# Local attention of a six-layer stack: 64 packed key slots per query in place of 128

## What was changed

Scores are kept only for 64 key slots per query. The 128 queries are cut into three windows, `(first query, queries, first key)`, and each window's product is made on its own columns of the array, two heads on the two row halves. TensorE first writes the mask (bf16, through an identity) into both score banks, and the products accumulate on it. One VectorE reduction per bank gives the maxima of eight heads; the exponentials read PSUM. Two heads' probabilities fit one 128x128 transpose. The product with v is made on quarters of the array, and since its rows now hold key slots and not keys, four DMAs per sequence write shifted copies of v. There are five stages in place of four; one copy of v and one of the transposed probabilities are on VectorE.

```diff
+    SL = 64
+    WIN = ((0, 64, 0), (64, 32, 32), (96, 32, 64))
...
+            def shift_values(l):
+                with sp.Fori(0, B // 2) as j:
+                    for side in range(2):
+                        it = sp.snap(l * B + j * 2 + side)
+                        sp.wait_ge(v_done[0], it + 1)
+                        sp.wait_ge(v_done[1], it + 1)
+                        sp.dma_start(vw[0:64, side, 1, :, :], v[64:128, side, 0, :, :]).then_inc(vw_done[side], 16)
+                        sp.dma_start(vw[0:64, side, 0, :, :], v[32:96, side, 0, :, :]).then_inc(vw_done[side], 16)
+                        sp.dma_start(vw[64:128, side, 0, :, :], v[32:96, side, 1, :, :]).then_inc(vw_done[side], 16)
+                        sp.dma_start(vw[64:128, side, 1, :, :], v[0:64, side, 1, :, :]).then_inc(vw_done[side], 16)
...
-            def scores(q, i):
-                for k in range(HG):
-                    for side in range(2):
-                        r = slice(64 * side, 64 * side + 64)
-                        last = mm(SC[side][:, k * 128:(k + 1) * 128], qT[r, 4 * i + k, :], kT[r, 4 * i + k, :])
+            def scores(q):
+                for i in range(2):
+                    pe.wait_ge(qT_done[i], q.it + 1)
+                    pe.wait_ge(kT_done[i], q.it + 1)
+                    if later(q):
+                        pe.wait_ge(exp_done[i], q.it)
+                for side in range(2):
+                    mm(SC[side][:, :], ident_b[:, :], mask[:, :].unsqueeze(1).to_broadcast([128, 8, SL]), group=False)
+                for p in range(8):
+                    for a, n, b in WIN:
+                        for side in range(2):
+                            r = slice(64 * side, 64 * side + 64)
+                            last = mm(SC[side][a:a + n, p * SL:(p + 1) * SL], qT[r, p, a:a + n], kT[r, p, b:b + SL], start=False, group=False)
+                last.then_inc(score_done, 1)
+            def transpose_prob(q, i):
+                for k in range(HG):
+                    last = nc.tensor.transpose(PT[:, k * 128:(k + 1) * 128], prob[:, i, 2 * k:2 * k + 2, :].rearrange("p a b -> p (a b)"), ident[:, :])
...
-            def times_v(q, i):
-                for k in range(HG):
-                    for side in range(2):
-                        last = mm(OB[64 * side:64 * side + 64, k * 128:(k + 1) * 128], v[:, q.par, 8 * i + 2 * k + side, :],
-                                  probT[:, 2 * i + side, k, :])
+            def times_v(q):
+                mm(OB[:, 0:SL], ident_b[:, :], mask[:, :])
+                for k in range(4):
+                    for w, (a, n, _) in enumerate(WIN):
+                        for t in range(2):
+                            for side in range(2):
+                                last = mm((OB, PT)[t][64 * side:64 * side + 64, k * 128 + a:k * 128 + a + n], values(q.par, t, 2 * k + side, w),
+                                          probT[64 * t:64 * t + 64, 4 * side + k, a:a + n])
+                last.then_inc(av_done, 1)
...
-            def exps(q, g):
-                for k in range(HG):
-                    last = nc.scalar.activation(prob[:, g, k, :], prob[:, g, k, :], ACT.Exp, bias=nmax[:, g, k:k + 1], scale=-1.0,
+            def exps(q, i):
+                for p in range(8):
+                    last = nc.scalar.activation(prob[:, i, p, :], SC[i][:, p * SL:(p + 1) * SL], ACT.Exp, bias=nbias[:, i, p:p + 1],
+                                                scale=rnorm[:, q.par, 2 * p + i:2 * p + i + 1], accum_out=lsum[:, i, p:p + 1])
...
-            def group_max(q, g):
-                for k, h in enumerate(heads(g)):
-                    last = nc.vector.tensor_tensor_reduce(prob[:, g, k, :], SC[g % 2][:, k * 128:(k + 1) * 128], maskf[:, :],
-                                                          rnorm[:, h:h + 1], -3.0 * NEG, ALU.add, ALU.min, nmax[:, g, k:k + 1])
+            def bank_max(q, i):
+                nc.vector.tensor_reduce(nmax[:, i, :], SC[i][:, :].rearrange("p (k n) -> p k n", k=8), AX.X, ALU.max,
+                                        negate=True).then_inc(max_done[i], 1)
+            def max_bias(q, i):
+                nc.vector.tensor_tensor(nbias[:, i, :], nmax[:, i, :], rnorm[:, q.par, 0:16].rearrange("p (k s) -> p s k", s=2)[:, i, :],
+                                        ALU.mult).then_inc(bias_done[i], 1)
+            def copy_v(q, i):      # on VectorE for i = 1, on ScalarE for i = 0
+            def copy_probT(q, i):  # on VectorE for i = 1, on ScalarE for i = 0
...
-        STAGES = 4
+        STAGES = 5
...
-                for n in range(B, B + 3):
+                for n in range(B, B + 4):
```

More of the change, by code:

```diff
@@ L29 @@
 EXP_LN = "natural_log_exp_and_others"
-Seq = namedtuple("Seq", "it pos par place")
+Seq = namedtuple("Seq", "it pos par place half")
 Cond = namedtuple("Cond", "n pos par half")
@@ L70, in build @@
         eps = sb("eps", [128, 1])
-        maskf = sb("maskf", [128, 128])
+        mask_raw = sb("mask_raw", [128, SL])
+        mask = sb("mask", [128, SL], BF16)
+        ident_b = sb("ident_b", [128, 128], BF16)
         rot = sb("rot", [128, 2, 2, DH])
@@ L88, in build @@
         lnss = sb("lnss", [128, 32])
-        rnorm = sb("rnorm", [128, 32])
+        rnorm = sb("rnorm", [128, 2, 32])
         qT = sb("qT", [128, 8, 128])
         kT = sb("kT", [128, 8, 128])
[L93 to L99, removed]
+        v = sb("v", [128, 2, 2, 8, DH])
+        vw = sb("vw", [128, 2, 2, 8, DH])
+        nmax = sb("nmax", [128, 2, 8])
+        nbias = sb("nbias", [128, 2, 8])
+        prob = sb("prob", [128, 2, 8, SL])
+        probT = sb("probT", [128, 8, 128])
+        lsum = sb("lsum", [128, 2, 8])
+        rl = sb("rl", [128, 2, 8])
         oT = sb("oT", [128, 8, 128])
@@ L204, in build @@
         score_done = sem("score_done")
[L205 to L211, removed]
+        max_done = [sem(f"max_done{i}") for i in range(2)]
+        bias_done = [sem(f"bias_done{i}") for i in range(2)]
+        exp_done = [sem(f"exp_done{i}") for i in range(2)]
+        rl_done = [sem(f"rl_done{i}") for i in range(2)]
+        prob_done = [sem(f"prob_done{i}") for i in range(2)]
+        probT_psum = [sem(f"probT_psum{i}") for i in range(2)]
+        probT_done = [sem(f"probT_done{i}") for i in range(2)]
+        vw_done = [sem(f"vw_done{i}") for i in range(2)]
+        av_done = sem("av_done")
         oT_done = [sem(f"oT_done{i}") for i in range(2)]
@@ L281, in heads, with opening, steady, closing @@
             return [8 * (g // 2) + 2 * k + g % 2 for k in range(HG)]
-        STAGES = 4
[L288 to L295, removed]
+        STAGES = 5
+        def opening(l, n):
+            return [Seq(l * B + (n - s), n - s, (n - s) % 2, n - s, l * (B // 2) + (n - s) // 2) if n >= s else None for s in range(STAGES)]
+        def steady(a, n, side, half):
+            return [Seq(a - s, None, (side - s) % 2, n - s, half + (side - s) // 2) for s in range(STAGES)]
+        def closing(l, n):
+            return [Seq(l * B + (n - s), None, (n - s) % 2, n - s, l * (B // 2) + (n - s) // 2) if n - s < B else None for s in range(STAGES)]
         TURNS = 3
@@ L312, in _ @@
         def _(sp):
-            for dst, src in ((ident, "c_ident"), (maskf, "c_mask"), (hsel, "c_hsel")):
+            for dst, src in ((ident, "c_ident"), (mask_raw, "c_mask"), (hsel, "c_hsel")):
                 sp.dma_start(dst[:, :], t[src]).then_inc(ld_const, 16)
@@ L328, in load_attn @@
                 sp.dma_start(wqkv_raw.unsqueeze(1), t["Wqkv"][bass.ds(l, 1), :, :].rearrange("l p n -> p l n")).then_inc(ld_attn, 16)
-                sp.dma_start(wo[:, :, :], t["Wo"][bass.ds(l, 1), :, :].rearrange("l (c p) n -> p (l c) n", p=128)).then_inc(ld_attn, 16)
+                for half in range(2):
+                    for side in range(2):
+                        sp.dma_start(wo[64 * side:64 * side + 64, 4 * half:4 * half + 4, :],
+                                     t["Wo"][bass.ds(l, 1), :, :].rearrange("l (k h s d) n -> h s d (l k) n", h=2, s=2, d=DH)[half, side]).then_inc(ld_attn, 16)
                 sp.dma_start(scl[:, 0:1, :], t["q_scale"][bass.ds(l, 1), :].unsqueeze(0).to_broadcast([128, 1, DH])).then_inc(ld_attn, 16)
@@ L347, in _ @@
                     load_xin(n, side)
[L348 to L352, removed]
+            def shift_values(l):
[8 more added lines that the diff above has]
+                        sp.dma_start(vw[64:128, side, 1, :, :], v[0:64, side, 1, :, :]).then_inc(vw_done[side], 16)
+            with sp.Fori(0, L - 1) as l:
+                shift_values(l)
+                sp.wait_ge(wo_done, l * B + B)
+                load_attn(l + 1)
+                sp.wait_ge(ffn_done, l * NG * 2 + NG * 2)
+                load_ffn(l + 1)
+            shift_values(L - 1)
             sp.wait_ge(ffn_done, L * NG * 2)
@@ new lines, in transpose_prob, with values @@
+            def transpose_prob(q, i):
+                pe.wait_ge(prob_done[i], q.it + 1)
+                if i:
```

(209 more changed lines are left out.)

146 lines of the change are left out of this document (46 added, 100 removed).

## The computation

```python
# x: (32, 128, 128); 6 layers; 16 heads of 64; WINDOW = 32
bk2, bv2 = (look(bk), look(bv))            # window before + own window: 64 keys for 32 queries
mask = (it < jb) | (it > jb + w) | (jb == -1)
sim = jnp.einsum('bhwie,bhwje->bhwij', bq, bk2) * QK_SCALE
sim = jnp.where(mask, -jnp.finfo(sim.dtype).max, sim)
attn = jax.nn.softmax(sim, -1)
out = jnp.einsum('bhwij,bhwje->bhwie', attn, bv2)
...
for i in range(DEPTH):
    x = attn_layer(shift_tokens(x), Wqkv[i], q_scale[i], k_scale[i], Wo[i]) + x
    x = ffn_layer(shift_tokens(x), ...) + x
```

## Baseline

| | |
|---|---|
| time, median of 3 | 3734.63 us (3733.74 to 3735.35) |
| the profiled execution: time / span | 3736.04 us / 3733.8 us |
| busy over the whole span | PE 95%, DVE 86%, ACT 84%, POOL 67% |
| busy in 1000 to 1100 us (attention of a layer) | PE 100.00, ACT 96.10, DVE 92.40, POOL 82.38 us of 100 |
| busy in 800 to 900 us (feed-forward of a layer, mostly) | PE 80.28, DVE 75.38, ACT 49.77, POOL 38.40 us of 100 |
| granted TensorE clock in 1000 to 1100 us | 1.00 |
| matmul records, whole run | 32150 |

### One profiled run, no edit

How to read it: one execution, slowest core, us unless ns; L and a number is a source line. 1 busy time by engine, 2 the same in 40 slices (tenths; PEclk the granted TensorE clock), 3 DMA queues, 4 the chain that set the end, 5 groups by cost and what they waited for, 6 DMA issues and landing times.

```text
span 3733.8 us, 107155 instructions
## 1 busy us (share of the span) xinstructions
PE 3538.1 (95%) x32150; PEld 2903.0 (78%) x32150; DVE 3225.2 (86%) x11410; ACT 3120.4 (84%) x10429; POOL 2498.5 (67%) x2608
## 2 busy tenths in 40 slices
PE   7998999988999988999988999998999998999997
PEld 6776888866888876888876888876888875888885
DVE  5777999978999978999978999978999988999986
ACT  3446999976999976999986999985999985999993
POOL 1004888864888864888864888864888874888870
PEclk9999999999999999999999999999999998999998
DMA  1000000000000000000000000000000000000001
GB/s 54 15 14 1 1 0 0 0 24 7 1 0 0 0 24 7 1 0 0 0 24 7 1 0 0 0 12 19 1 0 0 0 0 30 2 0 0 0 0 46
DMA packets 29681, 27.29 MB, mean 7 GB/s; under 512 B 5454, under 2 KB 26956, under 8 KB 28748
## 3 DMA queue, kind: packets, MB, share of 16 engines
q1 hardware_dynamic: 29516, 25.30, 2.2%
HBM read 23.19 MB, written 2.10 MB: 7 GB/s over the span
## 4 chain that ended last, share of the span: by engine, by line
PE 80%; ACT 4%; DVE 4%; issue 3%; POOL 1%; DMA 0%; DVEq 0%; ACTq 0%; POOLq 0%; SPq 0%
PE bank L365 61%; PE bank L521 9%; PE bank L564 9%; ACT prob L811 2%; DVE resid L1190 1%; DVE hid_raw L1167 1%; ACT gate L878 1%; POOL region L1300 1%; DVE xr L1180 1%; DVE region L1073 0%; DVE xn L1185 0%; ACT region L794 0%; ACT hid L887 0%; ACT v L806 0%; DMA region<-in_x 0%
## 5 line engine op out<-in xcount | busy, mean ns | idle before, releaser
L811 ACT ACTIVATE prob<-prob,nmax 128x128 f32<-128x128 f32 x3072 | 1194.8, 396 | 2.9 <-DVE nmax L1096 2.9
L1294 POOL TENSOR_TENSOR region<-region 128x512 f32<-128x512 f32 x768 | 986.3, 1285 | 312.0 <-DVE region L1073 215.9
L365 PE MATMUL bank<-wqkv,xs 128*128 128x512 f32 x3456 | 1103.5, 429 | 35.7 <-issue 15.8
L1073 DVE TENSOR_TENSOR region<-bank,tab 128x1024 f32<-128x1024 f32 x768 | 917.2, 1213 | 28.0 <-ACT region L794 18.5
L1304 POOL TENSOR_TENSOR prob<-prob,rl 128x512 f32<-128x512 f32 x768 | 800.2, 1042 | 159.1 <-DVE rl L1102 157.7
L1096 DVE CUSTOM_DVE_ANT_0 prob<-bank,maskf,rnorm 128x128 f32<-128x128 f32 x3072 | 880.0, 347 | 14.1 <-issue 14.1
L365 PEld LDWEIGHTS bank<-wqkv,xs 128*128 128x128 f32 x3456 | 572.7, 192 | 177.8 <-issue 78.6
L1300 POOL TENSOR_TENSOR region<-region,rnorm 128x512 f32<-128x512 f32 x384 | 401.1, 1045 | 298.7 <-ACT rnorm L800 298.7
L811 ACT ACTIVATION_READ_ACCUMULATOR prob<-prob,nmax 128x1 f32 x3072 | 593.5, 193 | 0.0
L794 ACT ACTIVATE region<-bank 128x512 f32<-128x512 f32 x768 | 455.9, 594 | 80.3 <-PE bank L365 55.1
L1079 DVE TENSOR_REDUCE ss<-region 128x8 f32<-128x512 f32 x768 | 520.8, 679 | 0.0
(11 more groups left out here) (112 smaller groups left out, 4678.9 us busy)
## 6 DMA issues: line engine op xcount, KB each, us to landing
region<-in_Wqkv SPq DMA_DIRECT2D x6, 1536.0 KB, 6.4
wo<-in_Wo SPq DMA_DIRECT2D x6, 512.0 KB, 7.0
xin<-in_x SPq DMA_DIRECT2D x32, 64.0 KB, 1.8
xin<-in_fside SPq DMA_DIRECT2D x32, 64.0 KB, 1.9
out<-region SPq DMA_DIRECT2D x8, 256.0 KB, 2.3
w_raw<-in_W SPq DMA_DIRECT2D x6, 341.0 KB
w_raw<-in_W SPq DMA_DIRECT2D x6, 128.0 KB
w_raw<-in_W SPq DMA_DIRECT2D x6, 42.5 KB
```

What stands on the lines that cost most here:

```text
L365: return nc.tensor.matmul(out, lhsT, rhs, start=start, stop=stop, skip_group_check=not group)
L811: last = nc.scalar.activation(prob[:, g, k, :], prob[:, g, k, :], ACT.Exp, bias=nmax[:, g, k:k + 1], scale=-1.0, accum_out=lsum[:, g, k:k ...
L1073: nc.vector.tensor_tensor(uv[:, c, :, :].rearrange("p a (h d) -> p a h d", h=8), x, tb, ALU.mult).then_inc(rot_done[c], 1)
L1294: nc.gpsimd.tensor_tensor(u, u, w[:, :, ::-1, :], ALU.add).then_inc(add_done[c], 1)
```

## Forecast, written ahead of the run

TensorE was taken to bound the attention stage; less removed products and transposes, plus mask products, small records and waits, its 15.03 us iteration became 14.1 us. 3734 - 180 + 50 gave about 3610 us, range 3480 to 3850.

## Timing with the edit

The kernel now needs 15.3% more time.

The changed kernel takes 4306.88 us (median of 4, 4301.99 to 4311.04), the kernel before in the same comparison 3734.99 us: a ratio of 1.153, 95% interval 1.151 to 1.155. It is 572 us slower, where 125 us faster was forecast.

What follows compares the result with a forecast made beforehand.

Steps and rivals of the forecast that it cites:

- That TensorE bounds the attention stage: Attention stage: TensorE's chain holds nothing else, 15.03 us an iteration; savings there pay until VectorE or ScalarE binds.
- The price of the small records: TensorE, attention iteration: 192 small records instead of 64, estimated at 20 ns each, add 3.85 us.
- The rival that small records don't get below 27.8 ns: TensorE: 192 records cost 5.3 us, an iteration 15.2 us plus waits, about 3850 us; chance of slower overall 0.34.
- The saving from the old scores and products with v: TensorE, attention iteration: removing these 64 records saves about 4.7 us.
- The saving from half as many transposes of probabilities: TensorE, attention iteration: two of four groups of probability transposes go, saving 0.95 us.
- The mask products at 0.45 us: TensorE, attention iteration: the added mask products cost an estimated 0.45 us.
- VectorE at some 12 us of work and ScalarE at 11 to 12 us: Attention iteration: work left on these two engines after the change; neither binds alone.
- 0.4 us of new waits an iteration: Attention iteration: VectorE now stands between scores, maxima, copies and the product with v, adding 0.4 us of waits.
- The fifth stage at 5 to 10 us a layer: Each layer: the added fifth stage costs back an estimated 5 to 10 us.
- The v copies by DMA off the path: The v DMAs have two stages of time, so they stay off the path.
- The sum, 14.1 us an iteration and 3610 us: Whole kernel: 14.1 us an iteration saves 180 us over 192 iterations; 3734 - 180 + 50, about 3610 us.

Runs made afterwards that it cites:

- the first run: Against the changed kernel, the score products of all eight pairs run first in 64x64, then all in 64x32, same 96 records; 3928.88 us.

## Review

### Why the prediction was wrong

The main cause of the 572 us: the score products alternate between two shapes on TensorE's array, 64 rows by 64 columns and 64 by 32, in 16 pieces per sequence, and each change costs 0.14 us beyond the products themselves. The same 96 score records took 4.06 us in 16 pieces, 2.95 in 8 and 2.11 in 2, and the kernel 4306.9, 4085.3 and 3928.9 us. The 15 changes of a sequence make 2.1 us, about 403 us in 192 sequences. The trace of the changed kernel shows it record by record: each of the 335 changes of shape among the scores from 1000 to 1400 us has 0.145 to 0.149 us between two starts, where records of one shape start 0.10 us apart at most. That the array is emptied at a change, as the expectation of the first run has it, was the author's reading; the runs show the gap and its price alone.

The second cause: GpSimd's new list has an addition behind a wait for the norm, which comes after the scores, and TensorE's second transpose of q needs that addition. Moving the addition ahead of the wait, alone, gave 213 us (4093.8 us). With all score products in one shape (64x32, by cutting the first window of 64 queries in two, 128 records in place of 96) and nothing else changed it took 3809.5 us. The two are independent: with the addition moved and all score products in one shape the kernel took 3600.7 us, against 3732.4 us for the kernel before. The two causes make 616 us together, more than the 572 us lost, so by this sum the packing would have gained some 44 us without them.

Point by point:

- That TensorE bounds the attention stage, so that its time there is what counts: right for the kernel before. After the change it was 90% busy, and ahead of the second transpose of q a chain through other engines set the pace: TensorE's variance after the scores (1213.13), ScalarE's `rstd` (1214.21), GpSimd's addition (1214.60), TensorE's transpose (1215.92).
- The price of the small records, 20 ns for each of 192, 3.85 us an iteration: this is the step that failed. They took 4.06 us for the scores and 1.53 us for the product with v, 5.59 us. The product with v, all in one shape (64x64), cost 16 ns a record, under the estimate. The scores cost 42 ns a record, and the same 96 in two pieces 22 ns; the 15 changes make 2.1 of their 4.06 us, and without them 20 ns a record are left. So the price of a record was about right (the 10 ns of array time beside it was an estimate from the earlier trace rows; the lowest mean that a run showed is 11 ns, for 128 records in one shape), and the term that the forecast put at nothing was the change of shape. The estimate looked for one price per record between the array's time and the cheapest record seen, and asked only what a record costs, not what stands between two records of different shapes.
- The rival that small records don't get below 27.8 ns, giving 3850 us: wrong in mechanism, since 128 score records, all in one shape, took 11 ns each, and too small in size. With the forecast's own waits and fifth stage its sum would have been about 3880 us.
- The saving from the old scores and products with v, 4.7 us: too high. From start to start they took 2.20 and 2.04 us, 4.24 us. The row it was read from (38 records, 3.91 us) holds two projections that take 0.9 and 0.8 us there, not 0.7 each; and with 0.7 the sum would have been 5.0 us, so the 4.7 us doesn't follow from the rows.
- The saving from half as many transposes of probabilities, 0.95 us: right. They went from 1.72 to 0.79 us, 0.93 us.
- The mask products at 0.45 us: 0.52 us ahead of the scores and 0.12 us ahead of the product with v.
- VectorE at some 12 us of work and ScalarE at 11 to 12 us, neither binding alone: right, ScalarE a little over. VectorE was 67.7% busy of 17.90 us, 12.1 us; ScalarE 69.9%, 12.5 us.
- 0.4 us of new waits an iteration: this failed too. TensorE was idle for about 1.75 us. The forecast put the new waits on VectorE's copies and did not follow GpSimd's list, where 1.16 us arose; another 0.4 us, ahead of the scores, wait for ScalarE's copy of k. With both causes gone TensorE was idle for 0.57 us an iteration (95.90% busy of 13.95 us), near the 0.4 us.
- The fifth stage at 5 to 10 us a layer: 21 us remain for all six layers, 3.5 us each, by subtraction only.
- The v copies by DMA off the path: right, no wait names them.
- The sum, 14.1 us an iteration and 3610 us: the kernel with both causes removed came to 13.95 us and 3600.7 us. That shows that the gain was within reach, but that the two figures agree so well is partly luck. The added products took 3.58 us there and not 4.30, with 128 score records in one shape where the forecast had 96; the removed products had been 0.5 us smaller than forecast, and idle time was 0.2 us more.

The cost of a change could have been seen before. The chain of waits of the kernel before has the same four transposes at two prices:

```profile
1003.00 0.59 PE bank L521 x4
1003.59 0.44 PE bank L564 x4
```

The group at 0.59 us comes directly after a product with v in its shape of 128x64, the one at 0.44 us after other whole-array work: 0.15 us more. A group directly after scores in 64x128 (1000.25) also takes 0.59 us. Single records of that trace show the same: between a transpose and a product on part of the array, and back, 0.20 to 0.21 us pass from start to start, and 0.11 us between most transposes. No run isolates these changes as the runs above do those among the scores. The prediction used both prices and did not ask why they differ.

### What to carry to other kernels

When products are packed on parts of the array, count the changes of shape as well as the products: keep one shape through a whole group, even at the price of more products (here 128 records in 1.41 us in place of 96 in 4.06 us), or order the group so that each shape comes once (96 in 2.11 us). When a list of one engine is reordered, look at every wait in it and ask what stands behind that wait which another engine needs earlier; here one addition behind the norm's wait cost 213 us. Two prices for the same instruction in a trace, here 0.59 and 0.44 us for four transposes, are a question to answer before summing.

### What the runs showed of the hardware that was not expected

- A change between products of 64x64 and of 64x32 cost 0.14 us each time: the same 96 records took 2.11, 2.95 and 4.06 us in 2 pieces (shapes apart), 8 (blocks of two pairs) and 16 (the changed kernel).
- Three measured means of a small fp32 record: 11 ns for the 128 score records all in 64x32, on two row halves and four windows (1.41 us, the run with one shape); 16 ns for the 96 records of the product with v in 64x64 on quarters of the array, with 32 or 64 columns (1.53 us, the changed kernel); 29 ns for score records in 64x64 on two row halves (two every 58 ns, the run with the shapes apart). No run changes the number of parts in use alone.
- Halving the elements of an exponential with a sum did not make it cheaper: successive ones start 0.38 us apart for 128x64 out of PSUM (1214.81, 1215.19, 1215.57 in ScalarE's timeline after) and 0.39 us apart for 128x128 out of SBUF before (1003.01, 1003.40). The source changed as well, and the scale from a constant to one value per row, so the effects aren't told apart here.
